# Sliding-window attention in a two-layer tower: scores made twice, heads in the outer loop, V products in one visit

## The chip, the cores and the metric

The kernel runs on one core of a Trainium2 chip. Its engines work side by side and meet through semaphores: TensorE (PE) multiplies matrices into banks of PSUM, VectorE (DVE), ScalarE (ACT) and GpSimd (POOL) read and write those banks and the on-chip buffers, SyncE (SP) and ScalarE issue DMA transfers. The metric is device time of one execution in microseconds, as the median of several runs.

## The reference

Three networks run one after another, each adding its output to the last: a transformer tower, a set attention with inducing points, and a layer of 32 gated experts. Only the tower is touched. It has 8 batch elements of 512 tokens, width 192, two layers, 12 heads of 16 features. Each layer is this, cut to what matters:

```python
q, k, v = proj(Wq, bq) / sqrt(dh), proj(Wk, bk), proj(Wv, bv)
sb = einsum('bhnqd,bhnkd->bhnqk', q_tiles, k_tiles_of_the_band)  # tiles of 128: i-1, i, i+1
allowed = (jj - i >= 0) & (jj - i <= 2 * w)                      # w = 128
sb = sb + where(allowed & valid, key_bias, -1e9)                 # key 0 has -10000 in the band
sg = einsum('bhsd,bhgd->bhsg', q, k[:, :, [0]])                  # the global key
probs = softmax(concatenate([sg, sb], -1), -1)
out = probs_band @ v_band + probs_global @ v[:, :, [0]]
out[:, :, 0] = softmax(q[:, :, 0] @ k.T) @ v                     # the global query attends to all
x = ln(x + out @ Wo.T + bo)
x = ln(x + relu(x @ W1.T + b1) @ W2.T + b2)                      # 192 -> 768 -> 192
```

So each query sees the keys within 128 places on either side, and key 0; query 0 sees every key.

## The kernel before

The phase called "tower" treats an item (one batch element in one layer, 16 of them, numbered layer by layer) as 24 steps. A step is one query tile of 128 tokens (in the order 1, 0, 3, 2) and one pair of heads. Every engine has its own program, a loop over the same step numbers g, in which pieces of the neighbouring items are hung on steps: the item after (its turned input, Q and K products, V products; "before" in the code) and the item ahead (output projection, layer norm, up and down products; "after"). The order on each engine is therefore written out by the step numbers; what runs when is settled by waits between the engines. No planner is at work.

What happens to one step's pair of heads:

- TensorE, row scores (L503): queries times keys, two heads at once on the two halves of the array's rows. Queries and keys are held in pieces, a rounded high part and a low rest, stacked along the rows (three times 16), with one row of ones against one of key bias: 49 rows. A tile has 258 or 386 columns: two copies of the global key ahead of or behind two or three key tiles.
- VectorE (L957): one instruction adds the band of zeros and large negatives, writes the negated masked scores to `tower_prob`, and accumulates the negated maximum of each row into `tower_negmax`.
- ScalarE (L746): the exponential in place, with that maximum as its bias.
- TensorE, transposes (L541), a step later: each key tile of the probabilities is turned, 128x128, into a bank of `seam_tbank`.
- ScalarE (L802) or VectorE (L982, the first head of every other step) copies that bank to `seam_probT`, which has six slots.
- TensorE, V products (L520), every second step, four steps late: for four heads and each key tile, 17 columns of V (16 features and a column of ones, which gives the sum of the softmax) times 128 columns of probabilities; four heads lie in the four column groups of the array. They gather in `seam_obank`.

When a query tile is through, ScalarE copies `seam_obank` to `tower_oT` (L753), TensorE turns it back (L549), and VectorE adds the global key's part, which GpSimd has made (L713), and divides by the sum (L846 to L856). GpSimd also writes the global key's copies into the key stack (L697).

The stacks travel through memory: ScalarE and VectorE split the products of Q and K (L769, L869), SyncE stores them (L589, four DMAs) and loads them as twelve pieces of 192 KB into the query and key stacks of the item's parity (L598), some twenty steps ahead of their use. SyncE's program is not bound to steps: it runs item by item, as its waits let it. The rows of ones are set once at the start, by four DMAs on ScalarE's queue (L726) ahead of ScalarE's first copy (L761).

The last item's pieces overlap the first 47 steps of the next phase, the induction, which starts at step 367 of 384 (`FORE_AT`). There the same banks serve an attention of a like kind: scores (L1171), turned scores (L1196), exponentials of whole banks of 512 columns (L1554), V products of 512 columns (L1158), rows with the low parts of maxima (L1379).

## Time and profile before

| what | us |
|---|---|
| three runs, median | 2280.73 |
| three runs, least to most | 2278.41 to 2287.09 |
| profiled execution, span | 2279.8 |
| TensorE busy in it | 2002.3 (88%) |
| VectorE busy | 1394.6 (61%) |
| ScalarE busy | 1165.1 (51%) |
| GpSimd busy | 759.0 (33%) |
| first scores of the tower | 64.39 |
| TensorE's first instruction behind the tower | 1362.00 |

The page gives the busy time of each engine and draws it over the span in 40 slices; the groups and the timelines of the trace, further down, give the length of single instructions and the moment at which each began. "PE" rows of the timeline join neighbouring instructions of one line; the length in a row contains the drain at the end, which the next row may overlap, so the cost of a row to the engine is the distance to the next row's start. The rows on the waits name what ended an engine's idle time, and where. The tower takes from the start to 1362 us, so 60% of the span.

### The profile page before, as it was taken

What the parts mean: (1) busy time and instruction counts of PE and PEld (TensorE: products, weight loads), DVE (VectorE), ACT (ScalarE), POOL (GpSimd) and SP (SyncE); (2) the same over time, 40 slices, a digit from 0 to 9 for tenths busy, and PEclk for the clock granted to TensorE, in tenths of its full rate; (3) what the DMA queues carried; (4) which work ended last, traced back from release to release, by engine and by line L of the source; (5) the groups of instructions that cost most, each with busy time, mean ns of one, the idle gap of its engine ahead of it and who ended that gap; (6) DMA issues with size and microseconds to landing.
All of it is one profiled execution on the core that took longest, in us unless ns stands there. A gap on an engine that the chain in (4) does not pass through costs nothing. (4 is left out here: it accounts for less than half of the span.)

```text
span 2279.8 us, 44280 instructions
## 1 busy us (share of the span) xinstructions
PE 2002.3 (88%) x14601; PEld 1446.8 (63%) x14601; DVE 1394.6 (61%) x4684; ACT 1165.1 (51%) x2412; POOL 759.0 (33%) x958
## 2 busy tenths in 40 slices
PE   6899999999999999999998877888876359999986
PEld 4466666665666666666666645656555259999973
DVE  2465656556655655565566645777766637767757
ACT  2576666566666665666656324555644223333334
POOL 0021222222121212221223221234666735555556
PEclk8799999999999999999999786898767679999995
DMA  7541343044313422342250124432321277777654
GB/s 171 81 72 29 43 70 66 22 56 71 60 26 57 95 51 31 62 71 44 29 88 11 34 63 88 93 85 52 77 54 40 84 252 233 226 235 225 199 157 131
DMA packets 114997, 207.05 MB, mean 91 GB/s; under 512 B 23316, under 2 KB 47766, under 8 KB 114248
## 3 DMA queue, kind: packets, MB, share of 16 engines
q1 hardware_dynamic: 101640, 182.97, 36.3%
q0 software_dynamic: 10176, 17.09, 2.2%
q10 hardware_dynamic: 2960, 4.16, 0.6%
q8 instruction: 124, 2.03, 0.4%
q14 instruction: 97, 0.79, 0.1%
HBM read 147.53 MB, written 64.66 MB: 93 GB/s over the span
## 5 line engine op out<-in xcount | busy, mean ns | idle before, releaser
L746 ACT ACTIVATE tower_prob<-tower_prob,tower_negmax 128x386 f32<-128x386 f32 (+1 forms) x768 | 390.4, 556 | 307.7 <-DVE tower_negmax L957 307.0
L957 DVE CUSTOM_DVE_ANT_0 tower_prob<-seam_sbank,tower_band 128x386 f32<-128x386 f32 (+1 forms) x768 | 346.3, 488 | 133.8 <-PE seam_sbank L503 128.8
L541 PEld LDWEIGHTS seam_tbank<-sh_ident,tower_prob 128*128 128x128 f32 x1920 | 227.4, 142 | 131.4 <-issue 81.7
L541 PE MATMUL seam_tbank<-sh_ident,tower_prob 128*128 128x128 f32 x1920 | 283.8, 278 | 23.6 <-DVE seam_probT L982 21.3
L802 ACT ACTIVATE seam_probT<-seam_tbank 128x384 f32<-128x384 f32 (+1 forms) x576 | 227.9, 430 | 124.1 <-PE seam_tbank L541 121.8
L2197 POOL DMA_INDIRECT scratch_yt<-experts_y,experts_rows x190 | 185.8, 978 | 182.3 <-DVE experts_y L2339 149.8
L480 PE MATMUL seam_dbank<-tower_oxT,tower_w 96*128 96x512 f32 x384 | 191.5, 623 | 11.8 <-ACT tower_oxT L791 11.8
L503 PE MATMUL seam_sbank<-seam_k_st,seam_q_st 49*128 49x386 f32 (+1 forms) x768 | 161.0, 413 | 28.2 <-POOL seam_k_st L697 14.0
L2292 ACT ACTIVATE experts_hid<-experts_hbank,experts_w 128x256 f32<-128x256 f32 x190 | 79.9, 471 | 206.6 <-PE experts_hbank L2243 206.6
L2255 PE MATMUL experts_ybank<-experts_w,experts_hid 128*128 128x128 f32 x1520 | 185.1, 275 | 0.0
L2243 PE MATMUL experts_hbank<-experts_zT,experts_w 128*128 128x256 f32 x760 | 183.5, 385 | 1.6 <-ACT experts_zT L2279 1.6
L2255 PEld LDWEIGHTS experts_ybank<-experts_w,experts_hid 128*128 128x128 f32 x1520 | 177.2, 192 | 0.1
L713 POOL TENSOR_TENSOR tower_glob<-tower_vglob,tower_prob 128x102 f32<-128x102 f32 x128 | 46.6, 364 | 341.9 <-ACT tower_prob L746 225.9
L2243 PEld LDWEIGHTS experts_hbank<-experts_zT,experts_w 128*128 128x128 f32 x760 | 139.3, 193 | 17.8 <-issue 2.3
L398 PE MATMUL seam_dbank<-tower_w,tower_hid 128*128 128x192 f32 x768 | 141.0, 334 | 4.5 <-DVE tower_hid L931 4.5
L520 PE MATMUL seam_obank<-seam_probT,seam_v 128*17 128x128 f32 x3840 | 143.2, 276 | 1.6 <-DVE seam_probT L982 1.6
L1505 POOL DMA_INDIRECT scratch_zs<-induce_z,induce_slot x128 | 127.6, 997 | 35.6 <-issue 34.8
L417 PE MATMUL seam_dbank<-seam_xT,seam_wqk 96*96 96x512 f32 x256 | 132.8, 646 | 6.1 <-ACT seam_xT L761 6.1
L503 PEld LDWEIGHTS seam_sbank<-seam_k_st,seam_q_st 49*128 49x128 f32 x768 | 74.5, 185 | 96.9 <-issue 83.5
L398 PEld LDWEIGHTS seam_dbank<-tower_w,tower_hid 128*128 128x128 f32 x768 | 123.1, 190 | 17.8 <-issue 9.6
L1554 ACT ACTIVATE seam_probT<-seam_tbank 128x512 f32<-128x512 f32 x128 | 69.6, 598 | 109.2 <-PE seam_tbank L1196 64.4
L869 DVE SCALAR_TENSOR_TENSOR seam_qk<-seam_dbank,tower_cols,seam_qk 96x512 fp32r<-96x512 f32 x64 | 47.8, 746 | 115.2 <-ACT seam_qk L769 115.2
(329 smaller groups left out, 3516.4 us busy)
## 6 DMA issues: line engine op xcount, KB each, us to landing
experts_w<-ew SPq DMA_DIRECT2D x95, 578.0 KB, 4.2
scratch_qk<-seam_qk SPq DMA_DIRECT2D x64, 384.0 KB, 3.9
seam_q_st<-scratch_qk SPq DMA_DIRECT2D x96, 192.0 KB, 8.1
seam_k_st<-scratch_qk SPq DMA_DIRECT2D x96, 192.0 KB, 12.0
experts_rows<-scratch_zs SPq DMA_DIRECT2D x95, 132.0 KB
scratch_kq<-seam_qk SPq DMA_DIRECT2D x8, 1024.0 KB, 4.4
experts_res<-scratch_yt SPq DMA_DIRECT2D x8, 1024.0 KB, 6.8
seam_q_st<-scratch_kq SPq DMA_DIRECT2D x48, 128.0 KB, 4.4
```

What stands on the lines that cost most here:

```text
L398: mm = pe.matmul(bank[:, j * D:(j + 1) * D], lhs[:, k, t * P:t * P + P], rhs[:, k, :], start=(k == 0), stop=(k == kts - 1))
L417: mm = pe.matmul(bank[0:DP, :], wqk[layer][:, w, k, c * DP:c * DP + DP], xT[:, k, :], start=(k == 0), stop=(k == KT - 1))
L480: mm = pe.matmul(bank[:, :], w1[:, k, c * P:c * P + P], oxT[:, k, :], start=(k == 0), stop=(k == KT - 1))
L503: mm = pe.matmul(bank[:, 0:width(i)], stack(q_st[j], h0 + e)[:, i * P:i * P + P], stack(k_st[j], h0 + e)[:, first_key(i):first_key(i) + wi ...
L520: mm = pe.matmul(obank[32 * e:32 * e + W17, c:c + P], v[nq % 2][:, t, h0 + e, :], probT[(2 * gq + e) % PT][:, jb * P:jb * P + P], start=(j ...
L541: mm = pe.transpose(bank[:, jb * P:jb * P + P], prob[:, hg % PR, at + jb * P:at + jb * P + P], ident[:, :])
L746: act.activation(prob[:, hg % PR, 0:width(i)], prob[:, hg % PR, 0:width(i)], ACT.Exp, bias=negmax[:, hg % PR:hg % PR + 1], scale=-1.0).the ...
L802: turned.copied(act.activation(probT[(2 * (g - 1) + e) % PT][:, 0:at], bank[:, 0:at], ACT.Copy), ("t", g - 1, e))
L957: scores.copied(dve.tensor_tensor_reduce(prob[:, hg % PR, 0:width(i)], bank[:, 0:width(i)], band[:, BAND_AT[i]:BAND_AT[i] + width(i)], sca ...
L2197: pool.indirect_dma_start(out=a["yt"], out_offset=bass.IndirectOffsetOnAxis(ap=rows[q % ZB][:, h, E:E + 1].bitcast(U32), axis=0), in_=y[q ...
L2243: mm = pe.matmul(bank[:, j * TB:j * TB + TB], w[q % WW][:, W1 + c * P:W1 + c * P + P], zT[q % 2][:, :], start=True, stop=True)
L2255: mm = pe.matmul(bank[:, h * E:h * E + E], hid[q1 % 2][:, c, h * P:h * P + P], w[q1 % WW][:, W2 + c * E:W2 + c * E + E], start=(c == 0), s ...
```

## The change

The item's 24 steps are reordered: heads outermost. The loop goes over the six pairs of heads, and inside over the four query tiles (0, 1, 3, 2). Scores are made twice:

- The row scores (now L592) stay, but serve only to find each row's maximum. VectorE (`maxima`) does what it did, one step later, and the masked scores themselves are used for nothing but the global key.
- After a quad of heads (8 steps) TensorE turns the maxima of the quad (L603: 128 tokens by 16 columns). ScalarE copies the result rounded (L914), VectorE makes the rest (subtract), and SyncE writes both to two more rows of the query stack with four DMAs (`lower`, L661). The key stack has rows of ones against them, set once by eight more DMAs on ScalarE's queue (L843). A stack so used has 51 rows.
- Eleven steps after the row scores (`LAG_T`), TensorE makes the scores turned (L543): a tile of 128 keys against the two or three query tiles that see it. The negated maximum comes in through the two new rows. The bank was opened by a product of an identity with the band's two triangles of large negatives, in bf16 (`band_mask`, L532): 256 columns for a middle key tile, 128 for the first and the last.
- ScalarE takes the exponential straight from that bank to `probT` (L863), which has 16 slots. The transposes of the probabilities, and the copies behind them, are gone.
- V products (`values`, L560): one visit for a quad, at step 19 behind its first, over all four key tiles; each instruction has 256 or 384 columns and all four query tiles gather in one bank of 512.
- The part of the global key: GpSimd subtracts (`take_globals`), ScalarE takes the exponential of eight columns for each pair of heads (L918), GpSimd multiplies (`global_values`).
- The output of a quad, 512 columns, is copied (L924), turned (L574) and gathered for all four query tiles at once, three times an item in place of four.
- The pieces of an item keep their order but have new step numbers, counted from the item's own first step: `C_OT`, the start of the output projection, was step 29 and is 39. SyncE's program now goes by the same steps. The induction starts at step 380 of 384.

Cut to its core:

```diff
-        QUERY_TILES = (1, 0, 3, 2)
-        C_OT, C_O, C_STAT, C_X1, C_UP, C_DOWN = 5, (7, 8), 9, 12, range(13, 19), range(19, 23)
+        TILE_ORDER = (0, 1, 3, 2)
+        LOWER, PV, OUT_T, OUT_ROWS = 8, 19, 20, 21
+        C_OT, C_O, C_STAT, C_NORM, C_X1 = 39, (41, 42), 43, 45, 46
+        C_UP, C_DOWN = range(47, 53), range(58, 62)
...
+            def band_mask(u):
...
+                banks = [turned.claim(pe, ("t", u, e)) for e in range(2)]
+                for bank in banks:
...
+                    pe.matmul(at, identb[:, :], mask, start=True, stop=False, skip_group_check=True)
...
+            def turned_scores(u, banks):
...
+                if u % (2 * NT) == 0:
+                    quad = u // (2 * NT)
+                    pe.wait_ge(low_in[quad % 2], 16 * 4 * (quad // 2 + 1))
+                bl = blocks(t)
+                for e, bank in enumerate(banks):
+                    mm = pe.matmul(bank[:, 0:len(bl) * P],
+                                   stack(k_st[j], 2 * c + e, ROWS_T)[:, 2 + t * P:2 + t * P + P],
+                                   stack(q_st[j], 2 * c + e, ROWS_T)[:, bl[0] * P:bl[0] * P + len(bl) * P],
+                                   start=False, stop=True, skip_group_check=True)
...
+            def values(quad):
...
+                for t in range(NT):
...
+                    for h4 in range(QUAD):
+                        mm = pe.matmul(obank[32 * h4:32 * h4 + W17, bl[0] * P:bl[0] * P + len(bl) * P],
+                                       v[n % 2][:, t, QUAD * q + h4, :],
+                                       probT[slot(u + h4 // 2, h4 % 2)][:, 0:len(bl) * P],
+                                       start=(t == 0), stop=(t == NT - 1), skip_group_check=True)
...
-                    for jb, t in enumerate(bl):
-                        for e in range(QUAD):
-                            mm = pe.matmul(obank[32 * e:32 * e + W17, c:c + P], v[nq % 2][:, t, h0 + e, :],
-                                           probT[(2 * gq + e) % PT][:, jb * P:jb * P + P],
-                                           start=(jb == 0), stop=(jb == len(bl) - 1), skip_group_check=True)
...
-                        for jb in range(len(blocks(i))):
-                            mm = pe.transpose(bank[:, jb * P:jb * P + P],
-                                              prob[:, hg % PR, at + jb * P:at + jb * P + P], ident[:, :])
...
+                if has_pair(g - LAG_T):
+                    tbanks = band_mask(g - LAG_T)
...
+                if has_pair(g - LAG_T):
+                    turned_scores(g - LAG_T, tbanks)
+                quad = quad_at(g, LOWER)
+                if quad is not None:
...
+                    dense.filled(pe.transpose(bank[0:4 * NT, 0:P], negmax[:, quad % 2, :], ident[:, :]), ("m", quad))
...
+            def lower(quad):
...
+                for par in range(2):
+                    for part in range(2):
+                        row = 64 * par + ROWS_M + part
+                        sp.dma_start(q_st[n % 2][row:row + 1, 2 * q:2 * q + 2, :].bitcast(F32),
+                                     low[2 * NT * par:2 * NT * (par + 1), part, :].bitcast(F32))\
+                            .then_inc(low_in[quad % 2], 16)
...
+            for j in range(2):
+                for par in range(2):
+                    for p in range(64 * par + ROWS_M, 64 * par + ROWS_T):
+                        act.dma_start(seam.k_st[j][p:p + 1, :].bitcast(F32).rearrange("o (n q) -> o n q", q=86),
+                                      onesr[:, None, 0:86].broadcast_to([1, H // 2 * (S + 4) // 86, 86]))\
+                            .then_inc(kones_in, 16)
...
+            def exponentials(u):
+                for e in range(2):
+                    bank = turned.take(act, ("t", u, e))
+                    if 2 * u + e >= PT:
+                        act.wait_ge(pv_done, visits_before(u - PT // 2))
+                    n = len(blocks(turned_pair(u)[2])) * P
+                    turned.copied(act.activation(probT[slot(u, e)][:, 0:n], bank[:, 0:n], ACT.Exp), ("t", u, e))
...
-        FORE_END, FORE_AT = 24, LAYERS * B * NT * H // 2 - 17
+        FORE_END, FORE_AT = 24, LAYERS * B * NT * H // 2 - 4
```

The order on TensorE in the middle of the tower, before. A row is one line's instructions in a row: line, operation, output and inputs, shape of the output, count. L541 are the transposes, L503 the row scores, L520 the V products, L398 and L453 products of other items:

```order
L503 MATMUL seam_sbank<-seam_k_st,seam_q_st 128x386 x2
L520 MATMUL seam_obank<-seam_probT,seam_v 17x128 x12
L398 MATMUL seam_dbank<-tower_w,tower_hid 128x192 x6
L541 MATMUL seam_tbank<-sh_ident,tower_prob 128x128 x6
L503 MATMUL seam_sbank<-seam_k_st,seam_q_st 128x386 x2
L453 MATMUL seam_dbank<-seam_v,tower_pgT 12x192 x4
L541 MATMUL seam_tbank<-sh_ident,tower_prob 128x128 x6
L503 MATMUL seam_sbank<-seam_k_st,seam_q_st 128x386 x2
L520 MATMUL seam_obank<-seam_probT,seam_v 17x128 x12
L391 MATMUL seam_dbank<-sh_ident,x 96x128 x8
L541 MATMUL seam_tbank<-sh_ident,tower_prob 128x128 x6
```

Between one pair's row scores and the next stand one visit of transposes, and every second time one of V products. After, at a like place (L532 are the masks, L592 the row scores, L543 the turned scores, L430 products of other items, L560 the V products):

```order
L532 MATMUL seam_tbank<-tower_bandT,tower_identb 128x128 x2
L592 MATMUL seam_sbank<-seam_k_st,seam_q_st 128x258 x2
L543 MATMUL seam_tbank<-seam_q_st,seam_k_st 128x256 x2
L430 MATMUL seam_dbank<-seam_wvo,seam_xT 128x192 x4
L532 MATMUL seam_tbank<-tower_bandT,tower_identb 128x128 x2
L592 MATMUL seam_sbank<-seam_k_st,seam_q_st 128x386 x2
L543 MATMUL seam_tbank<-seam_q_st,seam_k_st 128x256 x2
L560 MATMUL seam_obank<-seam_probT,seam_v 17x256 x4
L560 MATMUL seam_obank<-seam_probT,seam_v 17x384 x2
L560 MATMUL seam_obank<-tower_probT,seam_v 17x384 x6
L560 MATMUL seam_obank<-tower_probT,seam_v 17x256 x4
L430 MATMUL seam_dbank<-seam_wvo,seam_xT 128x192 x4
```

Each step now opens with the masks, then row scores, then turned scores; the long pieces come behind them and so ahead of the next masks. The V products stand together, once a quad.

ScalarE's program at its start, before (L726 sets the rows of ones of the query stacks, L761 is the first copy, L769 the first split of Q and K):

```order
L720 UNCONDITIONAL_BRANCH
L726 DMA seam_q_st<-sh_onerow 1x24x128 x4
L761 ACTIVATE seam_xT<-seam_dbank 96x512 x2
L769 ACTIVATE seam_qk<-seam_dbank,tower_cols 96x512 x4
L776 ACTIVATE seam_pg,tower_pgst<-seam_dbank,tower_pgst 12x512
```

And after (L843 sets the rows of ones of the key stacks):

```order
L832 UNCONDITIONAL_BRANCH
L838 DMA seam_q_st<-sh_onerow 1x24x128 x4
L843 DMA seam_k_st<-sh_onerow 1x36x86 x8
L872 ACTIVATE seam_xT<-seam_dbank 96x512 x2
L880 ACTIVATE seam_qk<-seam_dbank,tower_cols 96x512 x4
L887 ACTIVATE seam_pg,tower_pgst<-seam_dbank,tower_pgst 12x512
```

Eight DMAs more stand ahead of the first copy. SyncE's program in the middle of the tower, after (L661 are the low rows, L627 the stores of the next item's Q and K, L651 its stacks, L634 its key bias):

```order
L668 DMA seam_padrow<-scratch_kb 1x512
L627 DMA scratch_qk<-seam_qk 96x2x512 x2
L661 DMA seam_q_st<-tower_low 1x8x128 x4
L627 DMA scratch_qk<-seam_qk 96x2x512 x2
L634 DMA seam_k_st<-scratch_kb 1x6x516 x2
L651 DMA seam_q_st<-scratch_qk 16x6x512 x3
L651 DMA seam_k_st<-scratch_qk 16x6x512 x3
```

The first quad's low rows stand between the two pairs of stores of the next item; those of the second stand behind the twelve transfers (the two rows of L651 that are last here come once more), and those of the third behind them, ahead of the next pad row. Before, SyncE's program for an item was one pad row, one key bias, four stores and twelve transfers.

## Rows read from the trace of the kernel before

**Rows 1.** Page: TensorE busy in 40 slices of the span, in tenths

```profile
PE   6899999999999999999998877888876359999986
```

**Rows 2.** Windows: stretch, length, busy us (instructions) by engine, clock, DMA, GB/s

```profile
300.00:1100.00 800.00, 765.80 (x6092) 516.68 (x6092) 477.74 (x1741) 491.93 (x1073) 189.25 (x273) 0.99 0.34 57
```

**Rows 3.** Timeline of the SyncE queue: start us, us, issues

```profile
600.43 9.46 SPq L589 DMA_DIRECT2D scratch_qk<-seam_qk  x4
...
677.62 9.47 SPq L589 DMA_DIRECT2D scratch_qk<-seam_qk  x4
```

**Rows 4.** Timeline of TensorE in four steps of an item: start us, us, group

```profile
613.70 0.87 PE L541 MATMUL seam_tbank<-sh_ident,tower_prob 128*128 128x128 f32 x6
614.50 0.39 PE L503 MATMUL seam_sbank<-seam_k_st,seam_q_st 49*128 49x258 f32 x2
614.82 1.57 PE L398 MATMUL seam_dbank<-seam_wvo,tower_oxT 96*128 96x192 f32 x8
616.22 0.60 PE L541 MATMUL seam_tbank<-sh_ident,tower_prob 128*128 128x128 f32 x4
616.75 0.39 PE L503 MATMUL seam_sbank<-seam_k_st,seam_q_st 49*128 49x258 f32 x2
617.07 0.85 PE L520 MATMUL seam_obank<-seam_probT,seam_v 128*17 128x128 f32 x24
617.85 1.57 PE L398 MATMUL seam_dbank<-seam_wvo,tower_oxT 96*128 96x192 f32 x8
...
621.50 0.60 PE L541 MATMUL seam_tbank<-sh_ident,tower_prob 128*128 128x128 f32 x4
621.94 0.49 PE L549 MATMUL seam_dbank<-sh_ident,tower_oT 128*128 128x128 f32 x3
...
622.68 0.63 PE L520 MATMUL seam_obank<-seam_probT,seam_v 128*17 128x128 f32 x16
623.24 1.57 PE L398 MATMUL seam_dbank<-tower_wvo,seam_xT 96*128 96x192 f32 x8
```

**Rows 5.** Groups by line, 300 to 1100 us: busy, mean ns | idle before, who ended it

```profile
L541 PE MATMUL seam_tbank<-sh_ident,tower_prob 128*128 128x128 f32 x1244 | 181.9, 277 | 14.6 <-DVE seam_probT L982 14.6
```

**Rows 6.** Timeline of TensorE in the induction

```profile
1458.12 1.05 PE L1158 MATMUL seam_obank<-seam_probT,induce_v 128*17 128x512 f32 x8
1459.11 0.44 PE L1253 MATMUL seam_dbank<-sh_ident,seam_wqk 128*128 128x128 f32 x2
...
1475.52 0.66 PE L1196 MATMUL seam_tbank<-seam_q_st 50*128 50x128 f32 x8
1476.02 0.49 PE L1171 MATMUL seam_sbank<-seam_q_st 48*128 48x512 f32 x2
```

**Rows 7.** Timeline of ScalarE in the induction

```profile
1335.00 1.08 ACT L1554 ACTIVATE seam_probT<-seam_tbank 128x512 f32<-128x512 f32 x2 [4.91 <-PE seam_tbank L1196]
```

**Rows 8.** One line's DMAs: low rows of the induction (issue ns min/median/max), then stack

```profile
L1379 SPq DMA_DIRECT2D seam_q_st<-seam_k_st x32: 572/575/1303, 1324.1 to 1581.2; - x32
...
DMA to landing us min/median/max: 1.8/1.9/3.1
...
DMA to landing us min/median/max: 3.5/10.3/17.2
```

**Rows 9.** Timelines of ScalarE and TensorE at the start, TensorE at two items

```profile
21.21 3.67 ACTq L726 DMA_DIRECT2D seam_q_st<-sh_onerow  x4
24.93 1.08 ACT L761 ACTIVATE seam_xT<-seam_dbank 96x512 f32<-96x512 f32 x2 [6.25 <-PE seam_dbank L391]
...
64.39 0.69 PE L503 MATMUL seam_sbank<-seam_k_st,seam_q_st 49*128 49x386 f32 x2 [14.04 <-POOL seam_k_st L697]
...
203.30 0.44 PE L503 MATMUL seam_sbank<-seam_k_st,seam_q_st 49*128 49x386 f32 x2
```

**Rows 10.** End of the tower: timeline of TensorE, and a window before it

```profile
1362.00 0.66 PE L1253 MATMUL seam_dbank<-sh_ident,seam_wqk 128*128 128x128 f32 x2 [5.03 <-PEq L270]
...
1300.00:1320.00 20.00, 15.38 (x42) 9.98 (x41) 11.13 (x35) 3.69 (x5) 8.77 (x8) 0.50 0.00 0
```

More of the change, by code:

```diff
@@ L716, in _ @@
+            for g in STEPS:
+                group = group_at(g, NT + 1)
+                if group is not None:
+                    take_globals(group)
+                group = group_at(g, NT + 3)
+                if group is not None:
+                    global_values(group)
+                for m, p in items(g):
+                    pieces(m, p)
                 if fore_step(g) is not None:
@@ L984, in _ @@
-                tq = tile_of(g, TILE_ROWS)
-                if tq is not None:
-                    gather(tq)
+                if has_pair(g - 1):
+                    maxima(g - 1)
+                quad = quad_at(g, LOWER + 1)
+                if quad is not None:
+                    bank = dense.take(dve, ("m", quad))
+                    dve.wait_ge(low_hi, quad + 1)
+                    dense.copied(dve.tensor_tensor(low[:, 1, :], bank[0:4 * NT, 0:P], low[:, 0, :].bitcast(F32),
+                                                   ALU.subtract), ("m", quad))
@@ L987, in _ @@
+                for m, p in items(g):
+                    pieces(m, p)
+                quad = quad_at(g, OUT_ROWS)
+                if quad is not None:
+                    gather(quad)
                 if fore_step(g) is not None:
@@ L1400, in step @@
                     sp.wait_ge(q1_out, 32)
[L1401 removed]
+                    turned.take(sp, tower_turned[0])
                     for j in range(2):
```

643 lines of the change are left out of this document (343 added, 300 removed).

## The prediction

> **What bounds the kernel now.** Read first the page's 40 slices [rows 1]: TensorE is busy nine tenths and more from the third slice to the 21st, which are the tower. One row over 800 us of the tower [rows 2] says who else is: TensorE 765.8 of 800, at a granted share of 0.99 of its 2.4 GHz, ScalarE 491.9, VectorE 477.7, GpSimd 189.3. So the tower's time is TensorE's list of instructions plus 34 us of gaps. Then the length of an item (one batch element in one layer): SyncE's stores of two items in a row start at 600.43 and 677.62 [rows 3], so an item takes 77.2 us, and a step (one pair of heads for one query tile, 24 an item) 3.2 us. Then what stands in a step, on TensorE's timeline [rows 4]: the distance from one row's start to the next is what a group costs the stream (the durations hold a drain that the next group overlaps). Last the groups by line, for what TensorE waits for [rows 5]: the transposes waited 14.6 us for the copies out of their banks, in 800/77.2 = 10.4 items, 1.4 us an item.
>
> **What goes.** Six transposes cost 614.50 - 613.70 = 0.80, four 616.75 - 616.22 = 0.53 [rows 4]. Two of the four query tiles have three key tiles, two have two, so 12 steps an item are of either kind: 12 x 0.80 + 12 x 0.53 = 16.0 us. A V visit costs 617.85 - 617.07 = 0.78 (24 instructions) or 623.24 - 622.68 = 0.56 (16), six of each: 8.0 us. Together 24.0 us an item on the bounding engine. ScalarE loses its copies, VectorE its share of them; neither bounds, so I count nothing for it.
>
> **What comes, per item.**
> - Turned scores. A score pair by itself (two heads on two halves of the rows, side by side) costs 614.82 - 614.50 = 0.32 for 258 columns; a third key tile adds its columns, 0.05. But here they follow row scores in the same form of the array, and the induction has that case: four pairs of 128 columns, followed by a pair of the same form, take 1476.02 - 1475.52 = 0.50, 0.125 a pair [rows 6]. So most of the 0.32 is the change into and out of the half-row form, paid once. I take 0.125 for 256 columns and 0.17 for 384: 12 x 0.295 = 3.5 us. Lower end 0.125 for all, 3.0; upper end the pair by itself, 0.37 and 0.32, 8.3.
> - Masks: two bf16 matmuls of 256 columns in 12 steps, of 128 in 12. No row shows bf16. The nearest below is the pair of 128 columns, 0.0625 a matmul: 12 x (0.25 + 0.125) = 4.5; above, the transposes, of which four followed by others of the same form take 621.94 - 621.50 = 0.44, 0.11 per 128 columns: 12 x (0.44 + 0.22) = 7.9. I take 0.27 and 0.18, one pass with a new load of the weights each: 5.4 us.
> - Change into the half-row form, which the transposes' rows hold now (0.80 - 6 x 0.11 = 0.14, 0.53 - 0.44 = 0.09): 24 x 0.11 = 2.6 us.
> - V products: the induction's eight instructions of 512 columns take 1459.11 - 1458.12 = 0.99 [rows 6], so two passes of about 0.44, in which four heads run side by side, and 0.1 to leave. With 384 columns two passes are 0.66, with 256 they are 0.44: a visit 2 x 0.66 + 2 x 0.44 + 0.1 = 2.3, three an item, 6.9 us.
> - Three transposes of the maxima: 3 x 0.25 = 0.8 us.
>
> Sum 19.2, so 4.8 us less work an item.
>
> The Trainium skill, "TensorE: Matmul & The Clock Gate", Back-to-back issue gap, puts a 128-column matmul in a stream with its weight load at 81 ns and an isolated one of 256 at N/2.4 + 2.5, 109 ns. By that, an estimate, the masks would be 24 x 0.081 + 24 x 0.109 = 4.6 us an item and the total some 13 us lower; no run here shows it yet.
>
> **New waits.** The 1.4 us for copies go. TensorE may now mask the next pair only when ScalarE has read both banks of the last one. Two exponentials of 512 columns take 1.08 in the induction [rows 7]; two of 384 some 0.9, with the drain before and the signal after 1.2 us. What covers it is the dense piece that TensorE does ahead of the mask: 616.22 - 614.82 = 1.4 for an output projection [rows 4], 1.8 for an up product (four passes of 512 columns at 0.11 per 128), 2.1 for a down product (12/8 of 1.4). It is shorter, 0.9, in the two steps that have only eight transposes, and in the step of the global V row; ahead of the first of them ScalarE is also late with the global row's exponential. I count 1.4 us an item. VectorE has 477.7/(10.4 x 24) = 1.9 us a step; where a normalisation or a gather falls on one, up to twice that, against 3.0 of TensorE: 0.7 us an item. Item: 77.2 - 4.8 - 1.4 + 1.4 + 0.7 = 73.1, say 73.0: 4.2 us saved.
>
> **The low rows.** After a quad's eight steps its maxima go through a transpose, a copy, a subtraction and four DMAs into the query stack. That is 1.8 us into the ninth step for ScalarE's exponentials and the copies, then four issues of 0.57 and 1.9 to land [rows 8]: done 6 us into it, wanted near the end of the eleventh, 8 us. Cost nothing, with 2 us of cover. For the item's second quad (sent from step 17) the DMAs stand behind the twelve transfers of the next item's stack, which land up to 17.2 us after their issue [rows 8], the last about 20 us after the first was issued. Started at step 12 they end near step 19, just when the low rows are wanted. I take no wait; the other end is rival D. Behind the first quad's low rows in SyncE's queue stand the second store of the next item, which waits until step 10 for its data anyway, and the next pad row; four issues push them by 2.3 us. GpSimd's part grows by some 20 small operations an item, beside 189.3 busy of 800 [rows 2].
>
> **Start, first items, end.** ScalarE issues eight more DMAs ahead of its first copy. Its four take 3.67 us now, and the copy starts right behind them, at 24.93 [rows 9]: 8 x 0.92 = 7.3 us later, and with it the first score, 64.4 to 71.7. Items 0 and 1 took 203.3 - 64.4 = 138.9 [rows 9]. They now save 2 x 4.2, and leave undone 11 turned pairs with mask (11 x 0.4), a V visit (2.3), five up products and four down products (5 x 1.8 + 4 x 2.1 = 17), but wait 8 us more for the first low rows and for exponentials that nothing covers: 138.9 - 8.4 - 4.4 - 2.3 - 17 + 8 = 115. Item 2 starts at 187, 16 us earlier. Items 2 to 15: 14 x 4.2 = 59 us. The last of them ended at 203.3 + 14 x 77.2 = 1284, and the tower 78 us later [rows 10]. What the first items left undone is still to come there: 17 us of products of item 14, 11 turned pairs at the pace of ScalarE (1.3) and two V visits, 36 us, of which I let 9 lie beside the induction's first steps, in which TensorE stands at 1.2 GHz and is busy 15.4 of 20 us [rows 10]. So 27 us more.
>
> **Sum.** 2279.8 - 16 - 59 + 27 = 2231.8. The execution profiled lies 0.9 us under the median of the runs, 2280.7, which makes 2233.
>
> **Rivals.**
> - A, the forecast: TensorE stays the bound, at 73 an item.
> - B, all new waits are covered and the masks are at their low end: 73.0 - 2.1 - 0.9 = 70.0, 16 x 3.0 = 48 us less, 2185. For it: VectorE and ScalarE are far from full. Against it: both come in bursts.
> - C, ScalarE's pair sets the step. A step without a long piece must run mask, scores, turned scores and exponentials one after another, and two banks give no slack. If half the steps wait 0.25 us longer than I take, 3.0 us an item are lost, and the time is 2233 + 48 = 2281, no change. For it: before, VectorE took 12 of 48 of these reads; now ScalarE takes all. Against it: a step with no piece would take 0.27 + 0.11 + 0.37 + 0.17 + 1.2 = 2.1, under the 3.0 of a mean step. The Trainium skill, "TensorEngine Tiling (Array Packing)", PSUM Bottleneck, speaks for it: packing speeds up TensorE and not the emptying of the banks, for which both ScalarE and VectorE should be used. The traces bear out that such a wait exists, the 14.6 us of rows 5, with both engines at it.
> - D, slower: the low rows of the third quad land late. The place is the first turned pair behind the stack's transfers; TensorE stands there, and with it everything queued on it. From 3.0 us a time (48/16) the gain is gone; if the stack starts two steps later than I take, the wait is 6 us, 16 x 6 = 96, 2329. For it speaks how the landings of one stack spread, 3.5 to 17.2 [rows 8]; against it the slack of the steps. The Trainium skill, "DMA: Bandwidth & Descriptors", Queues, rings and completion order, says that each engine consumes a queue's descriptors in ring order; the spread agrees, and by it the small transfers cannot pass the large ones.
> - E, slower too: with TensorE busy 77% the granted share was 0.50 [rows 10]. Were the new gaps to halve the clock in a tenth of the tower, an item would take 7 us more, 2345. By my waits TensorE stays 69/73 = 94% busy, so I doubt it.
>
> **How the numbers follow.** A 0.50, B 0.22, C 0.14, D 0.10, E 0.04. A measurement tells 0.5% (11.4 us) from no change. A and B are faster; a twentieth of A and most of C are within 0.5%: faster 0.73, same 0.13, slower 0.14. The range goes below B, to 2175, where turned scores and masks stand at their low ends. Upward, masks at 7.9 cost 2.5 x 16 = 40 us (2273), and a fifth of the way to the turned pairs' upper end, 4.8 x 16 / 5, 15 more; C is inside. I end at 2290. The forecast's own range is 2200 to 2265.
>
> **What would show it.** Right: the item's period at 73, turned pairs at 0.13 to 0.2 to the next group's start, mask pairs at 0.2 to 0.3, V visits 2.3, TensorE 94% busy, the first score near 72. C: TensorE's idle time ahead of the masks, ended by ScalarE, beyond 4 us an item. D: idle ahead of a turned pair, ended by the low rows' DMA, once an item. E: a granted share under 0.95 in the tower. I am wrong at the root if the period stays at 77 with TensorE still full: then masks or turned scores cost what the transposes did.

## The result: slower, by a collision on VectorE and the clock behind it

The changed kernel took 2348.16 us in the median of four runs (2339.01 to 2357.54), the kernel before 2283.91 in the same session. The ratio is 1.028, with a 95% interval of 1.023 to 1.032. Forecast were 2233, within 2175 to 2290: the measured time lies above the range, and the change makes the kernel slower where a gain was forecast. The two lines of the page to look at first, TensorE's busy tenths and its granted clock in 40 slices, of the changed kernel:

```profile
PE   6689999999999999999997876988787539999986
PEclk7578887999779997998978787688877769999995
```

TensorE is as full as before [rows 1], but its clock, which stood at its full level in all but a few short stretches of the tower, dips again and again. The window of 300 to 1100 us of the changed kernel (columns as in [rows 2]) says how far:

```profile
300.00:1100.00 800.00, 763.45 (x4332) 429.88 (x4331) 432.20 (x1585) 303.96 (x773) 201.25 (x365) 0.89 0.33 54
```

The granted share is 0.89, 0.99 before. The time in stretches, in us, as starts of the first row scores of items, of the first transposes behind the tower and of the experts:

| | before | forecast | after |
|---|---|---|---|
| first score | 64.4 | 71.7 | 70.5 |
| item 2 | 203.3 | 187 | 215.1 |
| item 15 | 1206.6 | 1136 | 1221.6 |
| behind the tower | 1362.0 | 1314 | 1430.3 |
| experts | 1845.6 | 1798 | 1923.5 |
| span | 2279.8 | 2232 | 2355.7 |

Of the 124 us between forecast and span, 28 arose up to the start of item 2, 57 in items 2 to 14 (77.4 us each for the 73.0 forecast), 31 in the end of the tower, 10 in the induction; the experts gave 2 back.

An item with little time at half clock is as short as hoped: item 5 took 72.5 us with 6.8 of them at half clock. What happens in the others stands in TensorE's timeline at step 22 of item 3 (start us, us, group, idle before and its releaser):

```profile
358.92 0.38 PE L532 MATMUL seam_tbank<-tower_bandT,tower_identb 128*128 128x256 bf16 x2
359.23 0.45 PE L592 MATMUL seam_sbank<-seam_k_st,seam_q_st 49*128 49x386 f32 x2
359.52 0.34 PE L543 MATMUL seam_tbank<-seam_q_st,seam_k_st 51*128 51x384 f32 x2
359.99 1.08 PE L423 MATMUL seam_dbank<-sh_ident,x 128*96 128x128 f32 x8
360.91 0.38 PE L532 MATMUL seam_tbank<-tower_bandT,tower_identb 128*128 128x256 bf16 x2
363.22 0.58 PE L592 MATMUL seam_sbank<-seam_k_st,seam_q_st 49*128 49x258 f32 x2 [1.93 <-DVE tower_negmax L971]
363.57 0.55 PE L543 MATMUL seam_tbank<-seam_q_st,seam_k_st 51*128 51x384 f32 x2
364.05 3.78 PE L513 MATMUL seam_dbank<-tower_oxT,tower_w 96*128 96x512 f32 x4
```

TensorE waits 1.93 us for VectorE to read the last row scores, and the up product behind the wait takes 3.71 to the next start, twice what it does at full clock. VectorE's timeline in the same stretch shows what kept it:

```profile
358.69 1.25 DVE L959 TENSOR_SCALAR x<-x,tower_mv,tower_rstd 128x192 f32<-128x192 f32 x4
359.85 0.37 DVE L1035 COPY tower_vglob<-seam_dbank 128x204 f32<-128x204 f32 x1
360.13 0.43 DVE L984 TENSOR_TENSOR tower_glob<-seam_dbank,tower_glob 128x272 f32<-128x272 f32 x1
360.60 0.25 DVE L988 RECIPROCAL tower_orec<-tower_glob 128x16 f32<-128x16 f32 x1
360.89 1.23 DVE L994 TENSOR_TENSOR x<-tower_glob,tower_orec 128x256 f32<-128x256 f32 x1
362.04 0.55 DVE L971 CUSTOM_DVE_ANT_0 tower_masked<-seam_sbank,tower_band 128x386 f32<-128x386 f32 x1
```

The layer norm of one item (L959), the copy of the next item's global V row (L1035) and the gather of the first quad (L984 to L994) have all come to step 21: 362.04 - 358.69 = 3.35 us in one piece, and the row scores that arrived meanwhile (L971) are read behind them. The windows around the wait, in the columns of [rows 2], show the price:

```profile
341.00:361.00 20.00, 18.82 (x146) 12.62 (x145) 16.13 (x66) 8.68 (x25) 10.23 (x13) 1.00 0.53 62
361.00:363.20 2.20, 0.29 (x3) 0.02 (x2) 2.07 (x5) 1.18 (x2) 2.12 (x2) 0.96 0.00 0
363.20:390.30 27.10, 27.08 (x71) 11.23 (x75) 7.45 (x28) 6.22 (x15) 4.49 (x12) 0.50 0.00 1
390.30:410.00 19.70, 19.70 (x113) 10.39 (x106) 10.72 (x37) 10.20 (x25) 2.40 (x9) 1.00 0.15 44
```

Behind a wait of 1.9 us TensorE, busy throughout, was granted 1.2 GHz for 27 us. The wait came in each of items 2 to 13, and the clock fell behind nine of the twelve, for 6.8 to 27.3 us, 184 us in all. If half of that is lost, it is 7.7 us an item, and the waits are 1.9: by this estimate an item of 77.4 would have been 68 without both.

### The profile page after: what moved, and what is told of

It is laid out like the page before. It is cut to its first block and busy times, and to the rows that moved or that the text cites. A ratio compares the mean times of both kernels' runs of the same rounds, so it can differ in the third digit from the quotient of the medians.

```text
span 2355.7 us, 39243 instructions
## 1 busy us (share of the span) xinstructions
PE 2038.8 (87%) x11961; PEld 1341.3 (57%) x11961; DVE 1336.6 (57%) x4492; ACT 879.1 (37%) x1964; POOL 790.5 (34%) x1118
## 3 DMA queue, kind: packets, MB, share of 16 engines
q8 instruction: 102, 1.67, 0.3%
## 5 line engine op out<-in xcount | busy, mean ns | idle before, releaser
L971 DVE CUSTOM_DVE_ANT_0 tower_masked<-seam_sbank,tower_band 128x258 f32<-128x258 f32 (+1 forms) x768 | 346.5, 488 | 155.7 <-PE seam_sbank L592 150.9
L863 ACT ACTIVATE tower_probT<-seam_tbank 128x384 f32<-128x384 f32 (+1 forms) x480 | 188.1, 443 | 264.0 <-PE seam_tbank L543 260.7
L513 PE MATMUL seam_dbank<-tower_oxT,tower_w 96*128 96x512 f32 x384 | 274.4, 854 | 2.8 <-DVE tower_low L1103 1.8
L592 PE MATMUL seam_sbank<-seam_k_st,seam_q_st 49*128 49x258 f32 (+1 forms) x768 | 175.1, 451 | 61.3 <-DVE tower_negmax L971 47.1
L863 ACT ACTIVATE seam_probT<-seam_tbank 128x256 f32<-128x256 f32 (+1 forms) x288 | 105.1, 417 | 323.5 <-PE seam_obank L560 193.4
L755 POOL TENSOR_TENSOR tower_glob<-tower_vglob,tower_pglob 128x136 f32<-128x136 f32 x96 | 39.8, 415 | 430.5 <-ACT tower_pglob L918 355.3
L532 PE MATMUL seam_tbank<-tower_bandT,tower_identb 128*128 128x128 bf16 (+1 forms) x768 | 138.8, 266 | 34.0 <-ACT tower_probT L863 24.4
L532 PEld LDWEIGHTS seam_tbank<-tower_bandT,tower_identb 128*128 128x128 bf16 x768 | 70.9, 104 | 169.1 <-issue 115.1
L592 PEld LDWEIGHTS seam_sbank<-seam_k_st,seam_q_st 49*128 49x128 f32 x768 | 79.8, 201 | 138.3 <-issue 68.2
L430 PE MATMUL seam_dbank<-tower_w,tower_hid 128*128 128x192 f32 x768 | 146.5, 343 | 0.0
L513 PEld LDWEIGHTS seam_dbank<-tower_oxT,tower_w 96*128 96x128 f32 x384 | 89.2, 257 | 99.0 <-issue 96.0
L543 PE MATMUL seam_tbank<-seam_q_st,seam_k_st 51*128 51x256 f32 (+1 forms) x768 | 133.9, 342 | 6.8 <-DMA seam_q_st<-tower_low 6.7
L430 PEld LDWEIGHTS seam_dbank<-tower_w,tower_hid 128*128 128x128 f32 x768 | 128.3, 196 | 13.6 <-issue 9.8
```

The costliest lines, as they stand in the source:

```text
L430: mm = pe.matmul(bank[:, j * D:(j + 1) * D], lhs[:, k, t * P:t * P + P], rhs[:, k, :], start=(k == 0), stop=(k == kts - 1))
L513: mm = pe.matmul(bank[:, :], w1[:, k, c * P:c * P + P], oxT[:, k, :], start=(k == 0), stop=(k == KT - 1))
L532: pe.matmul(at, identb[:, :], mask, start=True, stop=False, skip_group_check=True)
L543: mm = pe.matmul(bank[:, 0:len(bl) * P], stack(k_st[j], 2 * c + e, ROWS_T)[:, 2 + t * P:2 + t * P + P], stack(q_st[j], 2 * c + e, ROWS_T)[ ...
L592: mm = pe.matmul(bank[:, 0:width(i)], stack(q_st[j], 2 * c + e, ROWS_M)[:, i * P:i * P + P], stack(k_st[j], 2 * c + e, ROWS_M)[:, first_ke ...
L863: turned.copied(act.activation(probT[slot(u, e)][:, 0:n], bank[:, 0:n], ACT.Exp), ("t", u, e))
```

## The experiments

Two theories to begin with. "The gap": the wait lets the clock fall, and a change that takes the wait away gives back all of it. "The stream": the new list of products loads TensorE too lightly for the full clock, wait or not.

**The turning and the gather of the outputs moved by a step**, for all three quads.

```diff
-        LOWER, PV, OUT_T, OUT_ROWS = 8, 19, 20, 21
+        LOWER, PV, OUT_T, OUT_ROWS = 8, 19, 20, 22
```

> Only the step at which a quad's output is turned and gathered moves, from 21 to 22, so that it no longer falls on VectorE beside a layer norm and the copy of the global V row. Theory 'the gap': TensorE's wait of 1.93 us at each item's step 22 is what lets the granted clock fall to half for 7 to 27 us an item. Without the wait the clock stays at 0.97 or more from 220 to 1200 us, an item takes 69 to 71 us (77.4 now), and the time falls by 13 x 7 = 90 us and some for items 1 and 15, to 2230 to 2265. Rival 'the stream': the new list of products keeps TensorE too lightly loaded for the full clock whether it waits or not. Then only the wait itself is saved, 15 x 1.9 = 29 us, to some 2320, and the clock stays near 0.88.

Measured: 2231.63 us, ratio to the kernel before 0.978 (0.975 to 0.981). The item is 69.6 us. In TensorE's timeline at step 22 the row scores now follow the masks at once, and the up product costs 1.89 to the next start; the window shows the clock whole:

```profile
412.62 0.38 PE L532 MATMUL seam_tbank<-tower_bandT,tower_identb 128*128 128x256 bf16 x2
412.93 0.39 PE L592 MATMUL seam_sbank<-seam_k_st,seam_q_st 49*128 49x258 f32 x2
413.15 0.34 PE L543 MATMUL seam_tbank<-seam_q_st,seam_k_st 51*128 51x384 f32 x2
413.64 1.96 PE L513 MATMUL seam_dbank<-tower_oxT,tower_w 96*128 96x512 f32 x4
...
300.00:1100.00 800.00, 765.77 (x4863) 456.88 (x4861) 489.73 (x1793) 338.93 (x862) 229.13 (x414) 1.00 0.39 63
```

One number moved by one took 117 us off. The gap theory stands; that the list by itself would hold the clock down falls. The edit also puts TensorE's four turning products behind the transposes of step 21, so this run alone does not part the wait from the order around it; the runs below, which force a wait, do that in part.

**The kernel before, with a longer wait ahead of its up products.**

```diff
                                 dense.take(act, ("o", m, 1))
+                                for half_ in (slice(0, 256), slice(256, 512)):
+                                    act.activation(oxT[:, k, half_], bank[0:DP, half_], ACT.Copy).then_inc(paused, 1)
+                                act.wait_ge(paused, 2 * m + 2)
```

> The kernel before, in which ScalarE makes the first of the two copies that the up products wait for twice (the first time in two halves, with a wait for both). TensorE waits 0.99 us there as it is; with some 0.9 us more it waits 1.9 us at one place in each item, as the changed kernel does, with the old list of products around it. Theory 'the gap': the clock falls behind this wait in most items as well, and an item grows from 77.1 to 81 to 85 us: 2340 to 2400. Rival 'the stream': the old list holds the clock, an item grows by the wait alone, to 78.0, and the time is about 2280.7 + 14 x 0.9 = 2294.

Measured: 2308.63 us, ratio 1.011 (1.008 to 1.014). The wait came to 1.67 us, shorter than planned, and the clock fell behind it in six of items 2 to 13. TensorE's timeline and the windows there:

```profile
483.54 2.22 PE L480 MATMUL seam_dbank<-tower_oxT,tower_w 96*128 96x512 f32 x3 [1.67 <-ACT tower_oxT L794]
...
470.00:484.20 14.20, 12.25 (x105) 9.60 (x104) 10.13 (x43) 9.05 (x23) 5.58 (x6) 1.00 1.07 117
484.20:487.60 3.40, 3.40 (x10) 1.47 (x8) 0.00 (x0) 1.10 (x4) 1.77 (x2) 0.51 0.38 47
487.60:500.00 12.40, 12.40 (x78) 6.58 (x78) 6.30 (x24) 7.01 (x18) 1.23 (x6) 1.00 0.01 2
```

An item with the fall took 79.4 us, one without 77.7. So the wait alone lowers the clock in the old list too, but only for 3.4 us at a time: an item grew by 1.3 in the mean, between the 0.9 of the stream theory and the 4 and more of the gap theory. What made it last up to 27 us was open.

**The same with the first copy in four parts** (the edit stands against the run before).

```diff
-                                for half_ in (slice(0, 256), slice(256, 512)):
+                                for half_ in range(4):
```

> As c_pause, with the copy that is made twice cut in four parts the first time: some 0.4 us more, so that TensorE waits 2.0 to 2.2 us in place of 1.67 at the same place of each item. In c_pause the clock fell behind this wait in every second item, for 3.4 us; in the changed kernel behind 1.93 us in 11 of 13, for 7 to 27 us. Theory 'the length': it is the length of the wait that counts; then the clock now falls in nearly every item, for 7 us and more, and an item grows from 78.5 to 82 or more. Rival 'what follows': the old list of products brings the clock back at once; stretches of 3.4 to 7 us at most, in more items, and an item of 79 to 80.5.

Measured: 2304.61 us, one run. The wait grew only to 1.77. The clock fell in seven of items 2 to 13, five times for 3.4 us and twice for 13.7; these two items took 82.8 and 82.7 us. Only three of the seven falls, all of 3.4 us, stand behind the wait. The other four, both long ones among them, began some 3 us ahead of it, where TensorE had waited 0.22 us at most. Two windows around one of these, and the up product that should have waited:

```profile
319.00:322.50 3.50, 3.22 (x34) 2.07 (x33) 3.50 (x16) 2.58 (x7) 0.67 (x3) 1.00 1.09 131
322.50:336.20 13.70, 13.20 (x48) 7.04 (x46) 2.98 (x15) 6.68 (x17) 5.87 (x5) 0.50 0.32 39
...
325.85 3.75 PE L480 MATMUL seam_dbank<-tower_oxT,tower_w 96*128 96x512 f32 x4 [0.50 <-ACT tower_oxT L795]
```

The kernel before has three such falls of its own in items 2 to 13, of 3.4 us each, at the same place (at 319.9 us the first) and behind the same 0.22 us. There TensorE goes through transposes and products of few rows or columns. So neither side wins, and a fall does not need a long wait.

**A wait at another place of the new list**, with the gather moved: one exponential of step 12 made six times, then nine times:

```diff
+                    if g % PAIRS == PAUSE:
...
+                        for _ in range(5):
...
+                            act.activation(probT[slot(u, 0)][:, 0:2 * P], bank[:, 0:2 * P], ACT.Exp).then_inc(paused, 1)
+                            act.wait_ge(paused, repeats[0])
...
-                        for _ in range(5):
+                        for _ in range(8):
```

> As e_gather, with one exponential of step 12 of each item made six times (the last one counts), which keeps the two banks of the turned scores taken for some 3 us more and lets TensorE wait 1.5 to 2.2 us ahead of the masks of step 13, a place in the new list that no up product follows for ten steps. 'The length': the clock falls behind it for 7 to 27 us in most items, and an item grows from 69.5 to 75 or more. 'What follows': it is the up products behind the wait, four passes of 512 columns and a wait of VectorE and ScalarE between, that hold it low; then 3.4 to 7 us, and an item of 72 to 74.

Measured: 2259.99 us, one run; TensorE waited only 0.86 us, too little for a verdict: the clock never fell there, but once behind a wait of 0.92 at step 14, and in five items at step 21, for 3.4 us each, where no wait of the 5 us ahead was over 0.30. Hence the second:

> As e_gap, with the exponential made nine times in place of six: there TensorE waited only 0.86 us ahead of the masks of step 13, and the clock held at that place; now it should wait 2.0 to 2.2 us. 'The length': a wait of 2 us lets the clock fall for 7 to 27 us here too, and an item grows from 70.9 to 77 or more. 'What follows': stretches of 3.4 to 7 us behind step 13 in part of the items, and an item of 72.5 to 75.

Measured: 2287.43 us, one run. TensorE waited 2.11 us, longer than in the changed kernel. The clock fell behind it in five of items 2 to 13, each time for 3.4 us, and twice at step 21; items took 71.4 to 74.5. The length of the wait does not set the length of the fall. Timeline and windows at one:

```profile
402.81 0.27 PE L533 MATMUL seam_tbank<-tower_bandT,tower_identb 128*128 128x128 bf16 x2 [2.11 <-ACT seam_probT L864]
...
403.90:407.30 3.40, 3.40 (x13) 3.09 (x11) 0.46 (x5) 0.30 (x2) 0.00 (x0) 0.50 1.05 128
407.30:420.00 12.70, 11.46 (x72) 7.27 (x71) 10.20 (x40) 6.01 (x17) 2.90 (x6) 1.00 0.75 90
```

**The wait at step 22 again, but made by ScalarE**, and one at step 6, among the products of Q and K, with the exponential made seven and eight times (the edit stands against the run before):

```diff
-        paused, repeats, PAUSE = ph.sem("paused"), [0], 12
+        paused, repeats, PAUSE = ph.sem("paused"), [0], 22
```

> As e_gather, with one exponential of step 22 of each item (from the second on) made seven times, so that TensorE waits some 1.8 to 2.2 us ahead of the masks of step 22: the place of the wait of the changed kernel, but by ScalarE and with VectorE's burst gone. In e_gap2 a wait of 2.11 us at step 12 cost the clock only 3.4 us in five of 13 items. Theory 'the place': what stands around step 22, the transposes and thin products ahead and the up products behind, holds the clock low; then stretches of 7 to 27 us in most items, an item of 75 to 78, some 2330. Rival 'the burst': with the other engines on time the clock comes back at once, 3.4 us in part of the items, an item of 71.5 to 73, some 2275.

Measured: 2300.30 us, one run; TensorE waited 1.77 us. The clock fell behind it in three of items 2 to 13, for 17.1, 10.2 and 23.9 us, and once at step 21, for 3.4; the items that these falls reach into took 75.5 to 81.2, the rest some 71.7. Timeline and windows at the last:

```profile
650.96 0.38 PE L533 MATMUL seam_tbank<-tower_bandT,tower_identb 128*128 128x256 bf16 x2 [1.77 <-ACT seam_probT L864]
...
652.60:676.50 23.90, 23.86 (x51) 9.72 (x51) 5.62 (x20) 5.05 (x14) 2.54 (x9) 0.50 0.01 2
676.50:690.00 13.50, 13.09 (x87) 6.39 (x86) 6.36 (x22) 6.80 (x16) 0.78 (x3) 1.00 0.00 1
```

It fell more seldom than forecast by the theory of the place, but when it did it stayed down about as long as in the changed kernel, with VectorE on time.

> As e_gap22, with the repeated exponential in step 6, behind the first product of Q and K and ahead of the three others, which have the shape of the up products (96 rows, 512 columns). If products of this shape behind a wait hold the clock low, stretches of 7 us and more in most items, and an item of 74 or more. If it is the place at step 22 alone, 3.4 us in part of the items as in e_gap2, and an item of 71.5 to 73.

Measured: 2270.05 us, one run. The wait was only 1.4 us; the clock fell twice behind it, for 3.4 and 6.8 us. This is inconclusive on products of 96 rows and 512 columns.

What these runs say together: a wait of 1.4 to 2.1 us can halve the clock at each place tried, in two to six of twelve items, as the 1.93 us of the changed kernel do in nine. At step 22 of the new list, ahead of the up products, it then stays halved for 7 to 27 us, at steps 6 and 12 for 3.4 to 6.8, in the old list for 3.4. The wait is not the only thing that lowers it: at step 21 of the new list, and ahead of the up products of the old one, it fell behind waits of 0.3 us and less, and of these falls two lasted 13.7 us, with up products behind them. Which of the products around step 22 bring it down or keep it down was not separated.

**Only the first quad's gather moved.**

```diff
+            for at in (OUT_ROWS, OUT_ROWS + 1):
+                quad = quad_at(g, at)
+                if quad is not None and (quad % QUADS == 0) == (at > OUT_ROWS):
+                    return quad
```

> As the changed kernel, but only the first quad's output of an item is turned and gathered a step later; the other two keep their step. In e_gather TensorE waits 0.92 us an item at step 14 to 15 for the third quad's gather, which was moved closer to the output projection; in the changed kernel it did not wait there. If that wait is on the path, an item takes 68.4 to 68.8 us in place of 69.5, and the time is 10 to 16 us under e_gather, some 2218. If VectorE only takes the time elsewhere, the item stays at 69.5.

Measured: 2223.40 us, ratio 0.975 (0.972 to 0.978). TensorE's waits from 300 to 1100 us, with the gather moved for all three quads (line, releaser, us in all, times, longest):

```profile
PE seam_sbank L592 <- DVE tower_negmax L971: 11.1, 36, 0.4
PE seam_dbank L423 <- DVE x L1000: 11.1, 12, 0.9
```

and with only the first moved:

```profile
PE seam_tbank L539 <- ACT tower_probT L870: 7.6, 12, 0.6
PE seam_sbank L599 <- DVE tower_negmax L978: 4.9, 12, 0.4
PE seam_tbank L550 <- DMA seam_q_st<-tower_low: 3.8, 5, 1.5
```

The wait for the third quad's gather (L423, at the head of the output projection) is gone, and an item is 68.6, as expected. The medians differ by 8 us, a little less than forecast, and the intervals of the two ratios overlap.

**Masks left out** (the band is then not masked):

```diff
-                    pe.matmul(at, identb[:, :], mask, start=True, stop=False, skip_group_check=True)
```

> As e_gather, with the mask products left out: the turned scores open the banks themselves, and the band is not masked in the exponentials. The forecast priced the masks at 5.4 us an item, between 4.5 and 7.9. If the price is in TensorE's list, an item takes 4.5 to 7.9 us less than in e_gather, 72 to 126 us in all; if the exponentials or VectorE then set the pace of a step, under 3 us an item, and TensorE's waits grow by the rest.

Measured: 2229.14 us, one run; an item 68.8, only 0.8 under the 69.6 with masks. The waits took their place:

```profile
PE seam_sbank L591 <- DVE tower_negmax L970: 29.8, 61, 0.9
PE seam_dbank L423 <- DVE x L999: 13.7, 12, 1.1
```

and the granted share of the window fell from 1.00 to 0.98, mostly behind the second of these waits. VectorE follows so closely behind TensorE that work taken from TensorE alone now buys waits.

**Rows of ones set in the first steps.**

```diff
-            for j in range(2):
-                for par in range(2):
...
+            def key_ones(j, par):
...
+                if 0 <= g < 4:
+                    key_ones(*divmod(g, 2))
```

> As e_gather, with the eight DMAs for the rows of ones of the key stacks issued by ScalarE in steps 0 to 3 of the first item, two a step, in place of ahead of its first copy. They took 5.9 us of the start (eight of 0.71 and the way between). If the start is a chain through ScalarE's first copy, the first score comes at 64.5 in place of 70.5, and the time is 5 to 7 us under e_gather. If the DMAs now delay the first item's copies of Q and K, or its first exponentials, the gain is gone again, 0 to 2 us.

Measured: 2234.81 us, against 2231.63 with the rows set ahead of the first copy: no gain. The first score came at 68.4, 2.4 us earlier and not 6; items 1 and 2 started where they did.

**The induction four steps earlier.**

```diff
-        FORE_END, FORE_AT = 24, LAYERS * B * NT * H // 2 - 4
+        FORE_END, FORE_AT = 24, LAYERS * B * NT * H // 2 - 8
```

> As e_gather, with the induction begun four steps earlier, at step 376 of 384. In e_gather the stretch from the last item's first scores to the first products behind the tower is 196.8 us, 155.4 before; the forecast had 27 us more. If that end is a chain of steps that is shared between the tower's last products and the induction's first, four steps less of it are worth 4 x 2 to 4 x 3 = 8 to 12 us. If the induction's steps wait for the tower's products in any case (they use the same banks), the time stays within 3 us of e_gather.

Measured: 2240.05 us, 8 over the gather's run, where 8 to 12 less, or a time within 3, was expected; the intervals of the two ratios to the kernel before (0.980 and 0.978) overlap. From item 15's first score to the products behind the tower it took 196.3 us, 196.8 there: the end of the tower does not hang on the start of the induction. In the traces 4 of the longer time arose in items 0 and 1 and 6 in the induction; why is open.

**TensorE kept busy at the start.**

```diff
...
+            WARM = {0: 12, 1: 1, 2: 1, 3: 1, 4: 1, 10: 1, 11: 1, 12: 1, 13: 1}
             for g in STEPS:
+                warm(WARM.get(g, 0))
```

> As e_first, with products that nobody reads (identity times a block of the input, into the bank of the V products, which is free then) where TensorE waits at the start: 12 of them in the 14.3 us ahead of the first scores, one each in steps 0 to 4 and 10 to 13 of the first item. If items 0 and 1 are long because of the halved clock (the granted share was 0.5 from 45 to 117 us), the products of steps 5 to 14 run at the full clock, item 1 starts 8 to 15 us earlier than at 140.6, and the time falls by as much, to 2208 to 2215. If the waits for VectorE and ScalarE set the pace there, the filling changes nothing or costs up to 5 us.

Measured: 2216.79 us, ratio 0.972 (0.967 to 0.977). The windows of items 0 and 1, without and with the filling:

```profile
70.30:210.60 140.30, 117.68 (x561) 58.23 (x561) 66.50 (x253) 44.39 (x115) 22.63 (x58) 0.69 0.38 58
...
69.50:200.70 131.20, 109.91 (x577) 54.15 (x577) 66.53 (x253) 44.16 (x115) 22.65 (x58) 0.83 0.37 62
```

Work that nobody needs made the two items 9.1 us shorter. The medians differ by 7 us, and the intervals of the two ratios overlap, so that the gain in the whole time is not clear of noise. By its median it is the fastest version run here: 2.8% under the kernel before.

## Why the prediction was wrong, step by step

- **What goes**: as forecast; transposes, copies and their 14.6 us of waits [rows 5] are out of the trace.
- **What comes**: 2 of 19.2 us too dear in its sum, and further off in some of its parts. At full clock, with the first quad's gather moved, TensorE's timeline reads

```profile
341.20 0.38 PE L539 MATMUL seam_tbank<-tower_bandT,tower_identb 128*128 128x256 bf16 x2
341.51 0.39 PE L599 MATMUL seam_sbank<-seam_k_st,seam_q_st 49*128 49x258 f32 x2
341.74 0.34 PE L550 MATMUL seam_tbank<-seam_q_st,seam_k_st 51*128 51x384 f32 x2
...
349.86 0.28 PE L539 MATMUL seam_tbank<-tower_bandT,tower_identb 128*128 128x128 bf16 x2
350.07 0.44 PE L599 MATMUL seam_sbank<-seam_k_st,seam_q_st 49*128 49x386 f32 x2
350.35 0.28 PE L550 MATMUL seam_tbank<-seam_q_st,seam_k_st 51*128 51x256 f32 x2
350.56 1.98 PE L520 MATMUL seam_dbank<-tower_oxT,tower_w 96*128 96x512 f32 x4
```

  A mask pair of 256 columns with the change of form costs 0.31 (0.38 forecast), of 128 columns 0.21 (0.29); row scores with the turned scores behind them 0.28 + 0.21 = 0.49 here (0.37 + 0.125 = 0.495). So a turned pair was not the 0.13 to 0.2 of the forecast's sign, but the row scores ahead of it got cheaper by as much. The two matmuls of a mask pair start 55 to 68 ns apart at 128 columns and 107 to 120 at 256. A V visit took 510.72 - 508.44 = 2.28 in the changed kernel (2.3). Added up over ten items of the run with only the first quad's gather moved, masks with the change of form cost 6.3 us an item (8.0 forecast), turned scores less what the row scores saved 3.7 (3.5), V visits 6.8 (6.9), the turned maxima 0.4 (0.8): 17.2 for the forecast's 19.2.
- **New waits**: this step failed. "Where a normalisation or a gather falls on one, up to twice that" priced the two apart. The step numbers in the change put both into step 21 (`C_NORM` 45 = 24 + 21, `OUT_ROWS` 21, `A_V0` -3 = 21 of the item ahead), and the layer norm's length, 1.25 here, was 1.24 in the kernel before and could be read there. In place of 0.7 us an item the wait was 1.93, before the clock is counted. The exponentials, for which 1.4 an item was counted, cost 6.3 us in 800, or 0.6.
- **The clock**: this step failed too. The sum puts it at nothing in the tower; rival E had it, with a chance of 0.04, on the argument that TensorE would stay 94% busy. It was 95% busy (763.45 of 800), and the granted share was 0.89: a mean says nothing of one wait. E's mechanism is what came, and its 7 us an item was near the 7.7 estimated above, though the tenth of the tower that it started from was a guess. That its 2345 is so near 2348 is luck: of the 124 us over the forecast, items 2 to 14 hold 57, and the rest arose in the first items, the end and the induction, which E does not price by themselves. The Trainium skill, "TensorE: Matmul & The Clock Gate", A second HAM failure mode: psum-queue depth-cycling, tells of a kernel in which frequent short idle spells between groups of products, as TensorE goes through its PSUM banks, make the clock swing between its two levels. This trace agrees that a short wait can do it, with 1.93 us at a bank of scores.
- **The low rows**: rival D (whose sentence says third quad for the second) came in small: 5.6 us in 800, seven waits, the longest 1.6. No cost was forecast. In each of items 2 to 14 the second quad's rows were complete 0.5 to 2.2 us behind the stack's last piece, as D feared, though the first parts of them were there 3 to 5 us ahead of it; TensorE's wait for them is 0.5 us an item in the mean.
- **Rivals B and C**: with the collision gone an item is 69.6 or 68.6, near B's 70.0, but not by B's way: the waits were not all covered (2.1 us an item are left at 68.6), and TensorE's list was shorter than B has it: 66.4 us an item, where B has 69 less 0.9. C did not come: ScalarE ended 6.3 us of waits in 800.
- **Start and first items**: the first score was right to 1.2 us, in part by luck: with the eight DMAs out of its way it came only 2.4 us earlier, and not the 7.3 of the forecast. Items 0 and 1 took 144.6 us, not 115. No term stood for TensorE at half clock: its granted share was 0.69 there, 0.93 before. The filling, which brought it to 0.83, gave 9 us back; the other 20 were not taken apart.
- **End**: item 15 to the products behind the tower took 208.7 us, 178 forecast. With the collision gone it is 195.4; the other 17 stay unexplained, and an earlier induction does not touch them.

With that one step number at 22 the kernel took 2231.6 us, and 2233 were forecast. That is luck: its items 2 to 14 were 44 us shorter in all than forecast, its items 0 and 1 some 23 longer and its end 19 longer, and these cancel.

## What to carry to other kernels

Where work is hung on step numbers, write down for every engine and every step what falls on it, modulo the item's length, before believing a mean: one full step on an engine that is 54% busy (432.20 of 800 us) cost 5% here. A wait of TensorE of some 2 us must be priced with the clock that can fall behind it, here about four times the wait (7.7 for 1.9), and not with its own length. And when two engines have come close to each other, shortening the list of one alone gives little: taking 6.3 us of masks from TensorE's gave 0.8.

## What the runs showed of the hardware that was not expected

The granted clock stayed at half for 27.1 us while TensorE was busy for 27.08 of them, behind a wait of 1.93 us. The same wait left the clock whole in three of twelve items, and a longer one, 2.11 us at step 12, cost 3.4 us at half clock in five of twelve. The clock also fell with hardly a wait ahead: in the kernel before three times behind 0.22 us, and with the exponential of step 12 made six times in five items behind 0.30. Products without use, put where TensorE waited, raised the granted share of the first two items from 0.69 to 0.83 and made them shorter. What around steps 21 and 22 brings the clock down, and keeps it down so long, is open.
